# Cross-attention sums through SyncE and TensorE, and a gathered feed-forward, in a two-layer decoder

### What is the reference?

```python
# x (16, 56, 128); context (16, 1500, 128); bias (56, 1500); two pre-norm layers
x = x + self_attention_rope(ln(x))                      # layer 0, 16 heads of 8
q, k, v = ln(x) @ W_q, context @ W_k, context @ W_v     # 16 heads of 64
s = q @ k.T / 8 + bias * 2.0 ** -(head + 1)
x = x + (softmax(s) @ v) @ W_out + b_out                # cross-attention 0
xn = ln(x)                                              # feed-forward 0: experts choose tokens
p = softmax(xn @ gate_w).T                              # (8 experts, 56 tokens) for each sequence
top_p, top_idx = top_k(p, 14)                           # 14 tokens for each expert
y = gelu(xn[top_idx] @ w1) @ w2 * top_p                 # w1 (8, 128, 512), w2 (8, 512, 128)
x = x + zeros.at[top_idx].add(y)
x = x + self_attention_circulant(ln(x))                 # layer 1, 16 heads of 8
x = x + cross_attention(ln(x), context)                 # layer 1, 16 heads of 8, no bias ("late")
x = x + ffn(ln(x))                                      # 8 experts, gates over a threshold
```

### What was edited?

SyncE carries the reciprocals of three groups through DRAM; those of the last one are turned by TensorE against the identity and copied by ScalarE. Feed-forward 0 gathers the chosen tokens by a matmul with a one-hot matrix, 32 slots for each expert, four experts side by side in 128 partitions; each half of the 512 hidden columns goes through up, gelu, turn and down, and a second matmul spreads the weighted result. The first late key blocks move, ones and zeros for the late operands are filled on GpSimd during cross-attention 0, late products go in fours, and the second sequence's tail sums are taken in part by TensorE.

```diff
-            nc.scalar.preload_act_table(ACT.Sqrt)
             act.wait_ge(m["tr"], 2)
             act.wait_ge(m["trc"], 1)
             nc.scalar.activation(sm_T[:, 4:8, :], PS[:, 6, :].rearrange("p (g t) -> p g t", g=4), ACT.Copy)\
                 .then_inc(m["trc"], 1)
...
+            def turn_inverse(b, g):
+
+                pe.wait_ge(m["inv"], 2 * b + g + 1)
+                for j in range(SIZES[g]):
+                    c = GA * g + j
+                    mm = nc.tensor.matmul(PS[:, 7, j * 128:(j + 1) * 128], row_inv[:, c:c + 1].broadcast_to([128, 128]),
+                                          ident, start=True, stop=True)
+                mm.then_inc(m["turned_inv"], 1)
...
+                    if (mine, g) == (B - 1, 1) and k == 5:
+                        turn_inverse(mine, g)
...
+            pe.wait_ge(m["set_inv"], 1)
+            late_keys_tensor(pe, 0)
...
+        def carry_sums(sp, b, g):
+            sp.wait_ge(xa0["inv"], 2 * b + g + 1)
+            sp.dma_start(inv_kept[g], row_inv[:, GA * g:GA * g + SIZES[g]]).then_inc(inv_out[g], 16)
+            sp.wait_ge(inv_out[g], 16 * (b + 1))
+            if b:
+
+                sp.wait_ge(xa0["norm"], 2 * b + g - 1)
+            sp.dma_start(inv_cols[g], inv_kept[g].rearrange("(a p) t -> a (p t)", a=1)
+                         .broadcast_to([128, width(g)])).then_inc(ld_inv[g], 16)
...
-            def keep_sums(b, g):
-
-                act.wait_ge(m["inv"], 2 * b + g + 1)
-                if b:
-                    act.wait_ge(ld_inv[g], 16 * b)
-                act.dma_start(inv_kept[g], row_inv[:, GA * g:GA * g + SIZES[g]]).then_inc(inv_out[g], 16)
-
-            def spread_sums(b, g):
-                act.wait_ge(inv_out[g], 16 * (b + 1))
-                if b:
-                    act.wait_ge(m["norm"], 2 * b + g - 1)
-                act.dma_start(inv_cols[g], inv_kept[g].rearrange("(a p) t -> a (p t)", a=1)
-                              .broadcast_to([128, width(g)])).then_inc(ld_inv[g], 16)
+            def set_inverse(b, g):
+                act.wait_ge(m["turned_inv"], 1)
+                act.wait_ge(m["norm"], 2 * b + g - 1)
+                nc.scalar.activation(inv_cols[g].rearrange("p (c t) -> p t c", c=128),
+                                     PS[:, 7, 0:width(g)].rearrange("p (t c) -> p t c", c=128), ACT.Copy)\
+                    .then_inc(m["set_inv"], 1)
...
-                    if mine >= 0 and k == 4:
-                        keep_sums(mine, g)
-                    if mine >= 0 and k == 7:
-                        spread_sums(mine, g)
+                    if (mine, g) == (B - 1, 1) and k == 7:
+                        set_inverse(mine, g)
...
+                if (b, g) == (B - 1, 1):
+                    dve.wait_ge(m["set_inv"], 1)
+                else:
+                    dve.wait_ge(ld_inv[g], 16 * (b + 1))
...
-                    if before and k == 1:
+                    if before and k == 5:
...
+            for g in (1, 2, 3):
...
+            sparse_prepare(dve, chain)
...
+        END_ADDS = 2
...
+            def sum_chunk(b, c):
+                pe.wait_ge(m["exp"], STEP * (4 * b + 3) + c // 2 + 1)
+                sum_up(lambda j: late_p[4 * b + j][:, c, :], False, False)
+
+            def sum_end(adds):
+                pe.wait_ge(m["added2"], adds)
+                sum_up(lambda j: late_acc2[:, j, :], False, True).then_inc(m["sum"], 1)
...
-                if 0 < c <= NC and c % 2 == 0:
-                    product(0, c - 2)
-                    product(0, c - 1)
+                if 0 < c <= NC and c % 4 == 0:
+                    for i in range(4, 0, -1):
...
-                if 0 <= k:
-                    product(B - 1, 2 * k)
-                    product(B - 1, 2 * k + 1)
+                for i in {1: range(0, 4), 3: range(4, 8), 4: range(8, 10)}.get(k, ()):
+                    product(B - 1, i)
+            sum_begin(B - 1)
+
+            for c in (NC - 2, NC - 1):
+                sum_chunk(B - 1, c)
+            sum_end(LAST_ADDS * 4 + END_ADDS * 4)
...
+        def late_ones(pool, b):
+
+            if b:
+                nc.gpsimd.memset(late_q.bitcast(fp32)[:, :, :, QS:QCOLS], 0.0).then_inc(pool_step, 1)
+                halved[0] += 1
+                pool.wait_ge(pool_step, halved[0])
+            nc.gpsimd.memset(late_k[b][3 * QUAD:KROWS, :].bitcast(fp32), 1.0).then_inc(la["ones"], 1)
+            pool.wait_ge(la["ones"], b + 1)
+
...
+            for k in range(4 * END_ADDS):
+                add(B - 1, k)
...
+        LOGIT, TURNED, RANK_TURNED, SPREAD = 1, 2, 3, 4
+        GMAX, GATES, RANK, PICKED, PUT = 1, 2, 3, 4, 5
+        SPREAD_BANK, X_BANKS, UP_BANKS, TURN_BANKS, Y_BANKS, SUM_OUT = 2, (4, 0), (1, 3, 0, 5), (4, 2, 7, 6), (1, 3), 0
...
+        def sparse_tensor(pe, n):
...
+            pe.wait_ge(m["gate_dve"], RANK)
+            nc.tensor.transpose(PS[0:T, GATE_BANK, 256:256 + E], rank_probs[:, 0:T], ident[0:E, 0:E])\
+                .then_inc(m["gate_pe"], 1)
+            for g in range(2):
+                mm = nc.tensor.matmul(PS[:, SPREAD_BANK, g * 2 * T:(g + 1) * 2 * T], spread[:, g * 128:(g + 1) * 128], rank_probs,
+                                      start=True, stop=True)
+            mm.then_inc(m["gate_pe"], 1)
+
+            pe.wait_ge(m["gate_dve"], PICKED)
+            for g in range(2):
+                nc.tensor.matmul(PS[:, X_BANKS[g], 0:128], xhat, picked[:, g * 128:(g + 1) * 128],
+                                 start=True, stop=True).then_inc(m["x"], 1)
...
+            def up(i):
...
+                for j in range(4):
+                    mm = nc.tensor.matmul(PS[32 * j:32 * j + 32, UP_BANKS[i], 0:256], moe_x[g][:, 32 * j:32 * j + 32],
+                                          expert_w1(4 * g + j)[:, c], start=True, stop=True)
...
+            def turn(i):
...
+                for f in range(2):
+                    mm = nc.tensor.transpose(PS[:, TURN_BANKS[i], f * 128:(f + 1) * 128],
+                                             moe_h[g][:, (2 * h + f) * 128:(2 * h + f + 1) * 128], ident)
...
+            def down(i):
...
+                for f in (2 * h, 2 * h + 1):
+                    for j in range(4):
+                        mm = nc.tensor.matmul(PS[32 * j:32 * j + 32, Y_BANKS[g], 0:D],
+                                              moe_hT[g][:, f, 32 * j:32 * j + 32], expert_w2(4 * g + j)[:, f, :],
+                                              start=f == 0, stop=f == NF - 1)
...
+            up(0)
+            up(1)
+            turn(0)
+            up(2)
+            turn(1)
+            up(3)
+            turn(2)
+            down(0)
+            turn(3)
+            for i in range(1, 4):
+                down(i)
+            for g in range(2):
+
+                pe.wait_ge(m["y"], g + 1)
+                mm = nc.tensor.matmul(PS[0:T, SUM_OUT, 0:D], weigh[:, g * T:(g + 1) * T], moe_y[g],
+                                      start=g == 0, stop=g == 1)
+            mm.then_inc(m["out"], 1)
...
+        def sparse_scalar(act):
+            m = moe
+            act.wait_ge(m["gate_dve"], GMAX)
+            nc.scalar.activation(G, PS[0:T, GATE_BANK, 0:E], ACT.Exp, bias=g_stat[:, 0:1],
+                                 accum_out=g_stat[:, 1:2]).then_inc(m["gexp"], 1)
+            for n in range(1, 4):
+                late_keys_scalar(act, n)
+            nc.scalar.preload_act_table(ACT.Gelu)
+            act.wait_ge(m["x"], 2)
+            nc.scalar.activation(moe_x[1], PS[:, X_BANKS[1], 0:128], ACT.Copy).then_inc(m["xs_act"], 1)
+            for i in range(4):
+                act.wait_ge(m["up"], i + 1)
+                nc.scalar.activation(moe_h[i // 2][:, i % 2 * 256:i % 2 * 256 + 256], PS[:, UP_BANKS[i], 0:256], ACT.Gelu)\
+                    .then_inc(m["act"], 1)
...
+        def sparse_vector(dve, chain):
...
+            chain.link(dve, nc.vector.tensor_tensor_scan(counted, ones[0:E, 0:T], gate_turned, 0.0, ALU.mult, ALU.add))
+            nc.vector.tensor_tensor(rank_probs[:, 0:T], counted, gate_turned, ALU.mult).then_inc(m["gate_dve"], 1)
+
+            dve.wait_ge(m["gate_pe"], RANK_TURNED)
+            nc.vector.tensor_tensor(
+                picked.rearrange("p (e s) -> p e s", e=E),
+                PS[0:T, GATE_BANK, 256:256 + E].rearrange("p (e s) -> p e s", s=1).broadcast_to([T, E, SLOTS_E]),
+                slot_row[0:T, :].rearrange("p (e s) -> p e s", e=1).broadcast_to([T, E, SLOTS_E]), ALU.is_equal)\
+                .then_inc(m["gate_dve"], 1)
...
+            both = PS[:, SPREAD_BANK, 0:4 * T].rearrange("p (g k t) -> p g k t", g=2, k=2)
+            chain.link(dve, nc.vector.tensor_scalar(put.rearrange("p (g t) -> p g t", g=2), both[:, :, 0, :],
+                                                    slot_col, None, ALU.is_equal))
+            nc.vector.tensor_tensor(weigh.rearrange("p (g t) -> p g t", g=2), put.rearrange("p (g t) -> p g t", g=2),
```

(225 more changed lines are left out.)

52 lines of the change are left out of this document (5 added, 47 removed).

### Where does the old version spend its time?

The page is one execution under the profiler, slowest core; times in us unless marked ns, Lnnn a source line. Parts: engine busy times, 40 slices in busy tenths (PEclk is TensorE's granted clock), DMA queues, the critical chain, the costliest instruction groups (busy, mean ns, idle before and its releaser), DMA issues.

```text
span 247.8 us, 4392 instructions; the slowest of 8 cores (236.8 to 247.8 us)
## 1 busy us (share of the span) xinstructions
PE 218.7 (88%) x1589; PEld 176.3 (71%) x1589; DVE 155.7 (63%) x399; ACT 137.4 (55%) x319; POOL 85.1 (34%) x93
## 2 busy tenths in 40 slices
PE   7899899993999999998498898779998999979795
PEld 6498755882889888787466895568766666548794
DVE  2253787962499697574135325549999999874421
ACT  4146478753278576655129448561577646533753
POOL 1073699600000000000005304995488887810000
PEclk9999999999799999999679999999999999999999
DMA  5999631298500400103100691895000000940000
GB/s 122 285 296 229 230 131 62 83 293 254 93 0 0 32 4 17 27 3 15 16 0 3 132 212 29 170 207 169 1 1 3 0 3 8 299 205 0 3 0 9
DMA packets 5720, 22.59 MB, mean 91 GB/s; under 512 B 1514, under 2 KB 2122, under 8 KB 4420
## 3 DMA queue, kind: packets, MB, share of 16 engines
q1 hardware_dynamic: 4404, 21.37, 31.6%
q10 hardware_dynamic: 1296, 0.95, 4.0%
HBM read 17.65 MB, written 0.06 MB: 71 GB/s over the span
## 4 chain that ended last, share of the span: by engine, by line
PE 55%; DVE 22%; DMA 10%; ACT 7%; issue 4%; SPq 0%; ACTq 0%; DVEq 0%
DVE ctxT L1043 7%; PE PS L515 5%; PE PS L1124 5%; DMA inv_kept<-sums 4%; PE PS L1115 4%; PE PS L504 4%; DVE inv_cols L1077 4%; PE PS L269 4%; DMA inv_cols<-inv_kept 4%; PE PS L529 3%; PE PS L505 3%; PE PS L506 3%; PE PS L531 2%; PE PS L530 2%; PE PS L894 2%
## 5 line engine op out<-in xcount | busy, mean ns | idle before, releaser
L610 ACT ACTIVATE HL<-PS 125x512 fp32r<-125x512 f32 (+1 forms) x48 | 25.7, 540 | 27.2 <-PE PS L515 21.6
L695 DVE TENSOR_TENSOR HL<-PS,HL 125x512 fp32r<-125x512 f32 (+1 forms) x48 | 29.6, 622 | 14.9 <-ACT HL L610 10.5
L679 DVE CUSTOM_DVE_ANT_0 plain<-PS,plain,consts 128x500 f32<-128x500 f32 x42 | 30.7, 734 | 8.2 <-PE PS L506 7.6
L788 POOL TENSOR_TENSOR HL<-plain,HL 128x500 fp32r<-128x500 f32 x3 | 3.7, 1241 | 85.9 <-ACT plain L783 85.9
L620 ACT ACTIVATE plain<-plain,sums 128x500 f32<-128x500 f32 x42 | 29.6, 706 | 6.1 <-DVE sums L687 6.0
L1043 DVE TENSOR_REDUCE ctxT<-PS 112x1 f32<-112x500 f32 x48 | 30.2, 672 | 0.1
L515 PEld LDWEIGHTS PS<-consts,plain 128*125 128x125 f32 x168 | 25.5, 189 | 3.2 <-ACT plain L620 0.8
L515 PE MATMUL PS<-consts,plain 128*125 128x128 f32 x168 | 26.4, 276 | 0.4 <-ACT plain L620 0.4
L529 PE MATMUL PS<-HL 125*128 125x512 f32 (+1 forms) x48 | 20.5, 427 | 4.8 <-DVE HL L695 4.8
L269 PE MATMUL PS<-ones 128*128 128x128 f32 x132 | 22.7, 314 | 1.3 <-DVE eps L1354 1.1
L1017 ACT ACTIVATE plain<-PS 125x448 f32<-125x448 f32 x36 | 18.5, 544 | 9.4 <-PE PS L870 8.7
(11 more groups left out here) (189 smaller groups left out, 442.8 us busy)
## 6 DMA issues: line engine op xcount, KB each, us to landing
weights_area<-in_experts SPq DMA_DIRECT2D x8, 1024.0 KB, 9.6
HL<-HL SPq DMA_DIRECT2D x20, 187.5 KB, 4.0
ctxT<-in_ctx_T SPq DMA_DIRECT2D x2, 750.0 KB, 17.9
plain<-in_bias SPq DMA_DIRECT2D x2, 750.0 KB, 18.0
weights_area<-in_ctx_V SPq DMA_DIRECT2D x2, 750.0 KB
weights_area<-in_fold SPq DMA_DIRECT2D x1, 1024.0 KB, 8.2
vo_w<-in_vo SPq DMA_DIRECT2D x1, 1024.0 KB, 27.4
HL<-plain SPq DMA_DIRECT2D x4, 187.5 KB, 4.1
```

Source lines behind the costliest of these rows:

```text
L610: nc.scalar.activation(pH[k % 3][:, 0:width(g)], PS[0:KC, 2 + k % 3, 0:width(g)], ACT.Copy)\
L679: nc.vector.tensor_tensor_reduce(prob[s][:, j * KB:(j + 1) * KB], PS[:, at % 2, 0:KB], bias_tile[s // GA][j], head_scale[:, s:s + 1], LOWE ...
L695: nc.vector.tensor_tensor(pL[k % 3][:, 0:width(g)], PS[0:KC, 2 + k % 3, 0:width(g)], pH[k % 3][:, 0:width(g)].bitcast(fp32), ALU.subtract) ...
```

### What were the times without the change?

| | |
|---|---|
| time, median of 2 runs | 248.41 us (247.25 to 249.57) |
| profiled execution, its own time | 250.14 us |
| span of its slowest core (core 0) | 247.8 us |
| busy PE / DVE / ACT / POOL | 218.7 / 155.7 / 137.4 / 85.1 us |
| chain that ended last | PE 55%, DVE 22%, DMA 10%, ACT 7%, issue 4% |

### What was expected?

The prediction took the kernel, where changed, as bound by waits and serial chains more than engine throughput. Terms of -8, -5, -2 and -1.5 us gave -16.5 on 248.4; allowing for new waits, 232.5 us, range 227 to 238.

### Did it help?

New time over old: 0.9529, so faster.

The changed kernel takes 236.86 us (median of 11 runs, 235.41 to 237.63); against the kernel before the ratio is 0.9529 (95% interval 0.9484 to 0.9575), a gain of 4.7% or about 11.7 us on 248.4. The forecast was 232.5 us, a gain of 16 us. The profiled execution took 236.0 us with a span of 234.2 us on core 1, its slowest. Some executions ran slower, with the cores of one die at a lower clock; medians here hold them, ratios do not.

A forecast was written before the change was run, and what follows sets the result against it.

The forecast's parts named there:

- 1 us given back: Cross-attention 0: TensorE's turn of the last group and the early key matmul were to cost about 1 us.
- 8 us net: Cross-attention 0: ScalarE's write wait and VectorE's read wait both go, about 5 and 4 us, less about 1.
- Feed-forward 0, forecast -5 us: Dense stage of 18.9 us replaced by a gathered one, serial behind the gate: -5 us.
- 8 and 6 were estimated: Feed-forward 0: 8 us to the gathered input, 6 us for the rest.
- Self-attention 1, forecast -2 us: ScalarE's table load leaves the chain (0.95 us of issue); normalisation falls from 1.38 towards 0.35 us: -2 us.
- products in fours move little: Late cross-attention: grouping the late products in fours was expected to change little; no size given.
- the sum: All terms together: -16.5 us on 248.4, before allowing for new waits.
- The late tail: Late cross-attention: eight tail additions left of 16, two chunks' sums (about 1 us) go to TensorE: -1.5 us.
- the way to 251 us: Rival: idle TensorE's clock falls in feed-forward 0 and self-attention 1, key remainders delay late stage; slower had chance 0.01.

### Why was the prediction right in direction and 4 us too low?

**The main cause of the gain is that cross-attention 0 no longer waits for its softmax sums' way through DRAM: their small write goes ahead of the expert load on SyncE's queue, and TensorE turns the last group's instead.** This part alone, put into the kernel before together with VectorE's later scaling, gave 239.07 us against 248.51 on the same chip (ratio 0.9643), some 9 of the 12.6 us that the whole change gained there (235.91 us). The prediction had read 5.4 us of ScalarE's waiting for the first write and 4.3 us of VectorE's for the last read, less 1 us given back, 8 us net; the mechanism held. With the 4 MB load issued ahead, the read followed the 2 KB write 11.0 us later on the profiled core, with the write ahead of the load 1.4 us later. Making only the load wait, in the kernel before, gave a ratio of 0.9876, about 3 us: ScalarE's longest wait on the write, 7.7 us on one core before, was then 1.5 us, while the last group's read still held VectorE for 3.4 to 4.1 us on four cores. The Trainium skill ("DMA: Bandwidth & Descriptors", Queues, rings and completion order) says that SP's and ACT's queues run on the same 16 engines, and that a DMA's semaphore increment lands only after every earlier write of its engine, across queues; these two traces agree. The price was read on a core that had both waits: cross-attention 0 took 97.7 and 97.9 us on two cores and 107.4 on that one. The time is that of the slowest core, so removing a stall that struck cores unevenly was worth almost its full size. The 1 us given back did not show: with this part alone every core took 96.0 to 96.1 us, under the two quickest before. What the later scaling does by itself, no run shows.

**Feed-forward 0, forecast -5 us: the stage held, but its preparation and the clock took some back.** From one normalisation to the next it fell from 21.1 to 16.0 us on five cores. The total was right by opposite misses: on core 2, from the gate's first product, the gathered input took 6.7 us and the rest 7.1, where 8 and 6 were estimated. On the three other cores TensorE's clock fell at the stage's start, and it took 17.2 (0.50 from 120 to 123 us on core 1; core 2, as little busy just before, kept 1.00). Fourteen filling products, matrices of ones whose results nobody reads, run there between the gate's steps, and on core 1 the chain that ended last passes through them; the first five, on core 1, then on core 2:

```profile
119.71 2.33 PE L290 MATMUL PS<-ones 128*128 128x128 f32 x10
```

```profile
119.47 1.36 PE L290 MATMUL PS<-ones 128*128 128x128 f32 x10
```

The preparation of the slots is paid earlier: with it left out, in a run that put the dense stage back with the moved keys, cross-attention 0 took 96.1 us, with it 97.1, though about half of that was lost again behind it, where the normalisation's scaling then took 0.84 instead of 0.35 us beside GpSimd's next operation. The preparation's last copy, the row L1164 below, comes between the finished sum on TensorE and the add to X, and ends 0.15 us after GpSimd's fill of ones (first VectorE's rows, then GpSimd's, of the changed kernel):

```profile
115.54 0.29 DVE L1163 TENSOR_REDUCE vo_w<-vo_w 128x1 f32<-128x128 f32 x1
115.86 1.11 DVE L1164 COPY vo_w<-consts 8x256 f32<-8x256 f32 x1
117.00 0.29 DVE L789 TENSOR_TENSOR X<-X,PS 112x128 f32<-112x128 f32 x1
```

```profile
111.73 5.09 POOL L1004 MEMSET HL<- 2x6000 f32 x1
```

**Self-attention 1, forecast -2 us, gave 1.0.** The normalisation beside GpSimd's fill did fall from 1.36 to 0.35 us, but the way from its start to the first late maximum shortened by 0.5 only: ScalarE's table load and two late-value evictions end at 151.80 and the queries follow behind them. The moved table load gave 0.47 instead of 0.95 us, for it now stands ahead of the late value eviction that frees TensorE's next bank. The fill's own stall was not removed; it moved into the copy above. The Trainium skill ("SBUF — State Buffer", SBUF: two separate sides) calls the port pair that VectorE and GpSimd share an exclusive lock: of a GpSimd operation and a VectorE operation in a two-port mode, the first to start holds it for its whole instruction, and the other waits. The long normalisation and the long copy fit that; that not every VectorE operation is held shows in the reduction above, 0.29 us beside the same fill. No run has the copy without the fill.

**The failed step is "products in fours move little", which the sum put at nothing.** The late tail gained 1.6 us (forecast 1.5), but 0.5 of it came from the second sequence's fours, as with all products in pairs it took 11.3 instead of 10.8 us; the sums through TensorE gave 1.1. In front of it the first sequence's fours cost more than that. They begin 2.6 us later after the first late maximum, 28.9 instead of 26.4 us. Just before, TensorE was busy for 2.43 of 3 us on core 1, and its granted clock fell to 0.50; two products' matmuls took 0.58 us instead of 0.36. From the first late maximum to the first sums it took 40.8 us on the cores without a fall and up to 43.7 on others, 40.4 before. With that one loop back in pairs no core showed the fall: 233.17 us against 235.91 on the same chip, 2.7 us back. So the fours cause the falls; what decides on which cores is open, as core 4 kept its clock at 2.42 of 3 us. The prediction had named a falling clock, but in feed-forward 0 and self-attention 1, as the way to 251 us; it put no price on it in the sum. The Trainium skill ("TensorE: Matmul & The Clock Gate", What's actually happening) has the gate follow how busy TensorE has been recently; the two kernels agree.

That 233.17 us comes within 1 us of the forecast 232.5 is partly luck: the larger gain in cross-attention 0 covers what self-attention 1 and the preparation fell short.

Open: with ScalarE carrying the sums again, the rest as changed, the kernel took 240.78 us (before: 246.81 us on that chip). Its slowest core spent 102.1 us in cross-attention 0, 5.0 more than the changed kernel and about its one wait of 5.2 us on the write. Why on none of its cores two long waits met, as on the core that took 107.4 us before, no run shows.

### What carries over to other kernels?

A small DMA whose result is awaited goes ahead of a bulk load, and its wait onto a queue that holds nothing urgent. Read a stall on every core before pricing it, since the slowest core sets the time. Before regrouping TensorE's work into larger batches, look at what it does while the first batch fills: a start 2.6 us later cost more here than the regrouping earned.

### What was not expected of the hardware?

TensorE's clock went to the 1.2 GHz level after a stretch in which it was busy for 2.43 of 3 us (81%) with no wait over 0.6 us, and differently from core to core in one execution: four cores of eight showed no fall, one of them after 2.42 of 3 us, and one lost 2.9 us against them. A VectorE copy of 8x256 elements took 1.11 us beside a GpSimd memset, a reduction of 128x128 just before it 0.29 us.
